# One core, gated cross-attention and FP4 feed-forward: maxima of scores over two PSUM banks, x1 rows stored and reloaded in pairs, exps before the last weight magnitude

### Which function is being tuned?

```python
# x [2, 2048, 512], ctx [2, 128, 256], 16 heads of 32, F = 1408
x = x + tanh(g_xattn[0]) * xattn(layernorm(x), ctx, ctx, Wq, bq, Wk, bk, Wv, bv, Wo, bo)
x = x + tanh(g_ffn[0]) * ffn(layernorm(x), w_gate, w_up, w_down)

def xattn(q, k, v, ...):
    qh, kh, vh = heads(q @ Wq + bq), heads(k @ Wk + bk), heads(v @ Wv + bv)
    attn = softmax(einsum('bhqd,bhkd->bhqk', qh, kh) / sqrt(32))
    return concat(einsum('bhqk,bhkd->bhqd', attn, vh)) @ Wo + bo

def ffn(x, w_gate, w_up, w_down):
    return fp4_linear(silu(fp4_linear(x, w_gate)) * fp4_linear(x, w_up), w_down)

def fp4_linear(x, w):            # blocks of 16 along the last dimension
    # scale = max|block| / 6; every value goes to the grid 0, .5, 1, 1.5, 2, 3, 4, 6
    return einsum('bsk,nk->bsn', fp4_quant_dequant(x), fp4_quant_dequant(w))
```

### What was edited?

Two PSUM banks become one tensor, and for all chunks but the last one reduction takes the maxima of two banks. `xr` is stored tile by tile between the stacking DMAs and loaded again in two halves, each after its own pair of tiles. ScalarE makes the exps of heads 0 to 3 before it takes the magnitude of the chunk's last weight unit. Apart from these, statistics, weight maxima, the load of w_down, the v product, the low part of the first q and some steps at the passage to the feed-forward layer stand at other places in the order.

```diff
@@ -63,7 +63,8 @@
         def sb(name, shape, dt, where=ctx):
             return where.enter_context(nc.sbuf_tensor(name, shape, dt))
 
-        bank = [ctx.enter_context(nc.psum_tensor(f"bank{i}", [P, 512], f32)) for i in range(8)]
+        pair = [ctx.enter_context(nc.psum_tensor(f"pair{i}", [P, 2, 512], f32)) for i in range(4)]
+        bank = [pair[i // 2][:, i % 2, :] for i in range(8)]
 
 
         ident = sb("ident", [P, P], f32)
...
@@ -149,7 +150,9 @@
         ctx_raw = qf[:, 0, :].rearrange("p (b d) -> p b d", b=B)
         ctx_t = parts2[:].bitcast(f32).rearrange("p (c k) -> p c k", c=CT)
         gu_raw = gate_up[:].rearrange("p a t n -> p (a t n)").bitcast(f32).rearrange("p (w t n) -> p w t n", w=2, t=FT)
-        dn_raw = gate_up[:].rearrange("p a t n -> p (a t n)").bitcast(f32)[:, 0:KT * F].rearrange("p (t n) -> p t n", t=KT)
+        LATE = F // 4
+        dn_raw = gate_up[:].rearrange("p a t n -> p (a t n)").bitcast(f32).rearrange(
+            "p (t s n) -> p t s n", t=KT, s=4)[:, :, :, LATE:2 * LATE]
         wq_halves = (slice(0, D // 2), slice(D // 2, D))
 
         cq = fac[:, 0:1]
...
@@ -244,24 +249,23 @@
                         sp.dma_start(ks[DK * r:DK * r + DK, g:H:G, :, :].rearrange("p h b k -> p h (b k)"),
                                      src[DK * g:DK * g + DK, :, :]).then_inc(s["ks_dma"], 16)
 
-                def stack_q(i):
-
-                    p = i % 2
-                    sp.wait_ge(s["qh_ok"], KT * (i + 1))
-                    for r in (0, 2):
-                        for g in range(G):
-                            sp.dma_start(qs[p][DK * r:DK * r + DK, g:H:G, :],
-                                         qh[DK * g:DK * g + DK, :, :]).then_inc(qs_dma[p], 16)
-                    sp.dma_start(qs[p][3 * DK:3 * DK + 2, :, :], zero.rearrange("r (o c) -> r o c", o=1)
-                                 .to_broadcast([2, H, CH])).then_inc(qs_dma[p], 16)
-                    sp.wait_ge(s["ql_ok"], KT * (i + 1))
+                def stack_rows(i, r, src):
+
                     for g in range(G):
-                        sp.dma_start(qs[p][DK:2 * DK, g:H:G, :], ql[DK * g:DK * g + DK, :, :]).then_inc(qs_dma[p], 16)
-
-                def residual(i):
+                        sp.dma_start(qs[i % 2][DK * r:DK * r + DK, g:H:G, :],
+                                     src[DK * g:DK * g + DK, :, :]).then_inc(qs_dma[i % 2], 16)
+
+                def stack_zero(i):
+                    sp.dma_start(qs[i % 2][3 * DK:3 * DK + 2, :, :], zero.rearrange("r (o c) -> r o c", o=1)
+                                 .to_broadcast([2, H, CH])).then_inc(qs_dma[i % 2], 16)
+
+                def residual(i, n):
                     if i >= 1:
-                        sp.wait_ge(s["x1_out"], 16 * TC * i)
-                    sp.dma_start(xr[:], xchunk(x_rows, row_of(i))).then_inc(s["xr_in"], 16)
+                        sp.wait_ge(x1_out[n], 32 * i)
+                    else:
+                        sp.wait_ge(s["v_ps"], 2)
+                    sp.dma_start(xr[:, 2 * n:2 * n + 2, :], xchunk(x_rows, row_of(i))[:, 2 * n:2 * n + 2, :]
+                                 ).then_inc(xr_in[n], 16)
 
                 def load_unit(w):
                     r = w.tile * P
...
@@ -273,6 +277,8 @@
 
                 def cross_unit(w):
 
+                    if not w.down and (w.tile + 1) * P > 2 * LATE and w.col == 0:
+                        sp.wait_ge(s["wred_d"], KT)
                     sp.wait_ge(s["w_lo"], w.u + 1)
                     hl = parts[w.part][:, 0:2 * w.width]
                     if w.down:
...
@@ -307,11 +311,10 @@
                     for w in in_[len(out_):]:
                         load_unit(w)
 
-                def store(i):
-                    for t in range(TC):
-                        row = row_of(i, t)
-                        sp.wait_ge(s["x1_ok"], TC * i + t + 1)
-                        sp.dma_start(x1_rows[row:row + P, :], xr[:, t, :]).then_inc(s["x1_out"], 16)
+                def store(i, t):
+                    row = row_of(i, t)
+                    sp.wait_ge(s["x1_ok"], TC * i + t + 1)
+                    sp.dma_start(x1_rows[row:row + P, :], xr[:, t, :]).then_inc(x1_out[t // 2], 16)
 
                 def body(i):
                     if i == last - 1:
...
@@ -323,9 +326,12 @@
                         sp.wait_ge(s["xt_ps"], KT * (i + 2))
                         sp.dma_start(xc[:], xchunk(x_rows, row_of(i + 2))).then_inc(x_in, 16)
                     exchange(i)
-                    if i == 0:
+                    if i == 1:
                         sp.wait_ge(s["wred_g"], 2)
-                        sp.dma_start(dn_raw, w_down.rearrange("(t p) n -> p t n", p=P)).then_inc(ld_raw[2], 16)
+                        sp.wait_ge(s["wred_u"], 2)
+                        for t in range(KT):
+                            sp.dma_start(dn_raw[:, t, :, :], w_down[t * P:(t + 1) * P, :].rearrange(
+                                "p (s n) -> p s n", s=4)).then_inc(ld_raw[2], 16)
                     p = i % 2
                     sp.wait_ge(s["nl_ok"], i + 1)
                     sp.dma_start(qs[p][3 * DK:3 * DK + 1, :, :], nh[:, :]).then_inc(s["nm_dma"], 16)
...
@@ -333,16 +339,30 @@
                     if i == 0:
                         sp.wait_ge(s["wsplit_l"], 3)
                     if i < last:
-                        stack_q(i + 1)
-                    if i == last:
+                        sp.wait_ge(s["qh_ok"], KT * (i + 2))
+                        stack_rows(i + 1, 0, qh)
+                        if i >= 1:
+                            store(i - 1, 0)
+                        stack_rows(i + 1, 2, qh)
+                        if i >= 1:
+                            store(i - 1, 1)
+                        stack_zero(i + 1)
+                        sp.wait_ge(s["ql_ok"], KT * (i + 2))
+                        stack_rows(i + 1, 1, ql)
+                    else:
                         sp.wait_ge(s["s_ps"], H * last)
                         for w in every:
                             if w.down:
                                 sp.wait_ge(w_st[w.slot], 16 * stores(w))
                         rows.load_down(sp)
+                        store(i - 1, 0)
+                        store(i - 1, 1)
                     if i >= 1:
-                        store(i - 1)
-                    residual(i)
+                        store(i - 1, 2)
+                    residual(i, 0)
+                    if i >= 1:
+                        store(i - 1, 3)
+                    residual(i, 1)
                     if i >= last - 1:
                         tiles.transposed(sp, 0, i - last + 1, i - last + 1)
 
...
@@ -352,19 +372,24 @@
                 stack_k(1, kh)
                 sp.wait_ge(s["k_l"], 1)
                 stack_k(2, kl)
-                stack_q(0)
+                stack_zero(0)
+                sp.wait_ge(s["qh_ok"], KT)
+                stack_rows(0, 0, qh)
+                stack_rows(0, 2, qh)
                 for i in range(NCH):
                     body(i)
 
                 def attended():
-                    store(last)
+                    for t in range(TC):
+                        store(last, t)
 
                 def before_load(i):
                     tile = i * P
-                    if tile == row_of(last - 1):
-                        sp.wait_ge(s["x1_out"], 16 * TC * last)
-                    if tile == row_of(last):
-                        sp.wait_ge(s["x1_out"], 16 * TC * NCH)
+                    for n in range(2):
+                        if tile == row_of(last - 1):
+                            sp.wait_ge(x1_out[n], 32 * last)
+                        if tile == row_of(last):
+                            sp.wait_ge(x1_out[n], 32 * NCH)
 
                 rows.sync(sp, attended, before_load)
 
...
@@ -470,23 +495,25 @@
                         o_low(i - 1, 1)
                     for w in before[4:5]:
                         unit_low(w)
+                    q_low(i + 1, 2)
                     if i >= 1:
                         o_low(i - 1, 2)
                         o_low(i - 1, 3)
                     for w in before[5:]:
                         unit_low(w)
-                    q_low(i + 1, 2)
                     q_low(i + 1, 3)
                     if here:
                         pool.wait_ge(s["wn_ok"], i)
                     for w in here:
                         unit_scaled(w)
-                    if i + 2 <= last:
+                    if i >= 2 and i + 2 <= last:
                         norm_stats(i + 2)
-                    else:
+                    if i == last - 1:
                         tiles.rstd(pool, 0, 0)
                     for w in here:
                         unit_back(w)
+                    if i < 2:
+                        norm_stats(i + 2)
                     if i == 0:
                         spread_weights()
                         pool.wait_ge(s["bo_ok"], 1)
...
@@ -712,15 +739,15 @@
```

(166 more changed lines are left out.)

38 lines of the change are left out of this document (19 added, 19 removed).

### Where does the old version spend its time?

The page is one execution under the profiler, slowest core; times in us unless marked ns, Lnnn a source line. Parts: engine busy times, 40 slices in busy tenths (PEclk is TensorE's granted clock), DMA queues, the critical chain, the costliest instruction groups (busy, mean ns, idle before and its releaser), DMA issues.

```text
span 1094.8 us, 18494 instructions
## 1 busy us (share of the span) xinstructions
PE 1032.8 (94%) x6384; PEld 512.9 (47%) x6384; DVE 931.3 (85%) x1988; ACT 448.2 (41%) x744; POOL 564.4 (52%) x590
## 2 busy tenths in 40 slices
PE   5979889998897998999999999999999999999997
PEld 3435445454453554444444444444444444444443
DVE  6978998797887659999989989998988999899863
ACT  3464656556655352333333333333333333333331
POOL 3275686796875443543544454354435444543532
PEclk8989999999999899999999999999999999999998
DMA  8953667676768544343343333334333332423342
GB/s 287 298 169 105 171 163 191 170 177 189 172 164 199 139 155 113 81 86 93 75 90 77 81 92 74 93 75 91 71 87 84 81 93 72 93 66 92 74 82 46
DMA packets 227676, 131.77 MB, mean 120 GB/s; under 512 B 178845, under 2 KB 193961, under 8 KB 227370
## 3 DMA queue, kind: packets, MB, share of 16 engines
q1 hardware_dynamic: 224048, 124.56, 45.4%
q10 hardware_dynamic: 3578, 6.56, 1.9%
HBM read 57.42 MB, written 19.66 MB: 70 GB/s over the span
## 4 chain that ended last, share of the span: by engine, by line
PE 70%; DVE 11%; DMA 6%; POOL 4%; SPq 3%; issue 3%; ACT 2%; ACTq 0%; DVEq 0%; POOLq 0%
PE bank L1604 40%; PE bank L1645 20%; PE bank L610 3%; DVE nm L1030 2%; DMA xr<-in_x_dram 1%; POOL xr L432 1%; PE bank L704 1%; PE bank L676 1%; DVE w_unit L1097 1%; PE bank L690 1%; DVE xr L1040 1%; DMA x_after_attention<-xr 1%; SPq L253 1%; PE bank L710 1%; PE bank L589 1%
## 5 line engine op out<-in xcount | busy, mean ns | idle before, releaser
L1604 PE MATMUL bank<-gate_up,qf 128*128 128x512 f16 (+1 forms) x2304 | 466.1, 362 | 3.2 <-DMA qf<-xhl 3.2
L1604 PEld LDWEIGHTS bank<-gate_up,qf 128*128 128x128 f16 x2304 | 225.2, 98 | 235.3 <-issue 5.3
L1645 PE MATMUL bank<-down_w,h_across 128*128 128x512 f16 x1056 | 235.2, 381 | 6.9 <-DMA h_across<-h_parts 4.8
L1562 POOL TENSOR_TENSOR h<-h,hsn 128x512 f32<-128x512 f32 (+1 forms) x96 | 93.2, 985 | 142.9 <-DVE hsn L1779 142.9
L1645 PEld LDWEIGHTS bank<-down_w,h_across 128*128 128x128 f16 x1056 | 103.6, 98 | 130.3 <-issue 8.0
L1692 ACT ACTIVATE bank<-h 128x512 f32<-128x512 f32 (+1 forms) x96 | 54.3, 566 | 231.2 <-DVE h L1750 231.2
L1570 POOL TENSOR_TENSOR h_parts<-h,h_parts 128x512 f16<-128x512 f32 (+1 forms) x96 | 101.8, 1074 | 0.0
L1030 DVE TENSOR_REDUCE nm<-bank 128x4 f32<-128x512 f32 x128 | 83.4, 685 | 20.2 <-PE bank L629 19.9
L1683 ACT CAST h_parts<-h 128x512 f16<-128x512 f32 (+1 forms) x96 | 55.9, 583 | 102.0 <-POOL h L1562 102.0
L676 PE MATMUL bank<-woh,ohl 128*128 128x512 f16 x256 | 82.0, 384 | 13.7 <-DVE xr L1040 8.4
L1400 POOL TENSOR_TENSOR xc<-xc,xs 128x512 f32<-128x512 f32 x32 | 33.9, 1058 | 108.8 <-DVE xc L1395 108.8
(11 more groups left out here) (182 smaller groups left out, 1616.3 us busy)
## 6 DMA issues: line engine op xcount, KB each, us to landing
qs<-qh SPq DMA_DIRECT2D x64, 128.0 KB
xr<-in_x_dram SPq DMA_DIRECT2D x8, 1024.0 KB, 5.2
x_after_attention<-xr SPq DMA_DIRECT2D x32, 256.0 KB, 2.8
xc<-x_after_attention SPq DMA_DIRECT2D x32, 256.0 KB, 2.9
yr<-x_after_attention SPq DMA_DIRECT2D x32, 256.0 KB, 3.0
out_dram<-yr SPq DMA_DIRECT2D x32, 256.0 KB, 2.0
xc<-in_x_dram SPq DMA_DIRECT2D x6, 1024.0 KB, 5.2
qs<-ql SPq DMA_DIRECT2D x32, 128.0 KB
```

Of the source, the lines that this page charges most:

```text
L1562: g.tensor_tensor(blocks(hb[p][:, a:b]), blocks(hb[p][:, a:b]), per_block(hsn[:, a // BLK:b // BLK], WIDE[c] // BLK), ALU.mult).then_inc(s ...
L1604: m = nc.tensor.matmul(bank[banks_of(i, c)[half]][:, 0:WIDE[c]], xt[:, a, :], w[:, kt, col:col + WIDE[c]], start=k == 0, stop=k == 3 * KT - 1)
L1645: m = mm(bank[7][:], across(ft, h), w[:, ft, :], start=ft == 0 and n == 0, stop=ft == FT - 1 and n == 2)
```

### How fast was the old version?

| | before |
|---|---|
| time, median of 3 (lowest, highest) | 1099.61 us (1096.25, 1100.5) |
| the profiled execution's own time | 1096.63 us |
| span of the profile | 1094.8 us |
| TensorE (PE) busy | 1032.8 us, 94% |
| VectorE (DVE) busy | 931.3 us, 85% |
| ScalarE (ACT) busy | 448.2 us, 41% |
| GpSimd (POOL) busy | 564.4 us, 52% |
| chain that ended last | PE 70%, DVE 11%, DMA 6%, POOL 4% |

### Did it help?

The edit hardly moved the run time (+0.44%).

The changed kernel takes 1103.52 us (median of 9 runs, 1099.27 to 1105.99) against 1099.61 us (median of 9, 1095.23 to 1101.62): a ratio of 1.0044, with a 95% interval of 1.0026 to 1.0063. It is slower by 0.4%, outside the predicted range of 1082 to 1099 us, where it was forecast to be faster. The profile of the kernel after is of its fastest execution (1099.27 us; the other eight took 1101.88 to 1105.99 us), so its span shows less of the loss than the medians do.

The account below looks back on a forecast made before the run. TensorE was taken to bound the attention, but not alone: VectorE was busy 42.8 of 46.2 us in chunk 1. Terms summed to a 9.5 us gain, giving 1090 us, between 1082 and 1099 us.

Parts of the forecast that it names:

- the paired maxima give almost nothing: Attention chunks: a pair takes about 1.13 us, some 0.5 us less VectorE per chunk, eaten by the first pair's later start.
- VectorE's work up to the last rounding stays: Output product: its 7.7 us of waits for xr shrink where statistics follow the first output, but this limits the gain: 1 us.
- Exps ahead of the last magnitude: 1 us net: Scores' 6.6 us wait for exps mostly goes, but the last rounding and the first sums come later: 1 us net gain.
- 2 us from residual rows in halves: GpSimd gains perhaps 3 of 8.17 us idle per chunk; where its weight units set the exps, 2 us over all chunks.
- 2.5 us in chunk 1: Moments with their statistics and one weight maximum leave the stretch ahead of chunk 1's first sums: 2.5 us gain.
- 1.5 us at the first feed-forward tile: The tile is quantised earlier, which takes 1.5 of the 3.2 us of waiting before its products.
- 1.5 us in chunk 0: Chunk 0 loses a weight maximum ahead of its scores: 1.5 us gain, out of 8.0 us of waits for nl.
- The strongest way to the other side: Delayed rounding and heavier stretches between sums in chunks 0 to 2 cost a microsecond in each of seven chunks: 1104 us.

### Why was the prediction wrong?

**The main cause.** The kernel became 0.4% slower because the first normalisation of the attention output was put behind a two-bank reduction of score maxima. It started 1.5 us later in each of the chunks 1 to 5 than in the same kernel with one reduction per bank. TensorE's third spread product (it lays out the reciprocals of the sums, in the bank that this normalisation has to free) stood 0.89 us for it, TensorE made no scores meanwhile, and VectorE then had none to reduce. With the pairs kept and only that normalisation moved one pair earlier the kernel took 1094.96 us, 0.4% less than the old one and 8.6 us less than the changed one at 1103.52. With one reduction per bank in their place it took 1093.77 us. Two independent ways of taking the wait out give the same time, so the late normalisation is the cause and the wide reduction itself is not. The pairs put alone into the old kernel made it 1106.64 us, 0.7% slower. There another wait grew as well: TensorE's first spread product waited 7.2 us in all for GpSimd's part of the reciprocals, against 2.0 us in the old kernel and none in the changed one.

**Step that failed: "the paired maxima give almost nothing".** The prediction put the pairs at nothing, 0.5 us of VectorE's work saved in a chunk against a start one group of scores later; they cost 8.6 us. Their durations were forecast rightly: a pair takes about 1.14 us in a row (two in 2.35 us) where two singles take 1.2. Also the trade named, a start one group of scores later, was there, 0.7 us; but it costs nothing: with four single maxima first the start was 0.72 us earlier and the end the same, because VectorE takes a pair in 1.14 us while two groups of scores come in 1.3, and so had made it good within three pairs. What was left out is the third party. The normalisations stand between the maxima, and TensorE waits for them between its scores. The diff moves two of the four places and leaves the first, behind maximum 6, which reads as unchanged; but where maxima come in pairs, "behind 6" means behind 7. In the trace before, no wait of these products for a normalisation is listed, but their weight loads already did, six times and 1.3 us in all, so there was little slack to spend.

**Why 0.9 us of waiting cost 1.3 us and more in a chunk.** Ahead of it the pair in front of the normalisation waited 0.54 us for its second bank, and behind it VectorE lacked scores for 0.19 and 0.32 us. From the maxima to the last rounding of the weight units VectorE works almost without a gap, and the chunk's first sums wait for that rounding. In chunk 4, which has no weight maxima, the maxima ended 1.32 us later and the sums started 1.47 us later. The prediction had this chain ("VectorE's work up to the last rounding stays") and used it to discount gains, but did not ask what would delay its start. Of what the normalisation's place cost in chunks 1 to 5, 6.0 us lie ahead of the first sums, and 3.2 us behind them in chunks 2 and 3, where the clock fell: TensorE began those sums at half the clock (0.58 and 0.50 granted over 2 and 3 us) and in chunk 3 took 10.98 us from there to the end, while with the normalisation moved it had 1.00 and took 9.47. The Trainium skill, page "Perfetto Trace Analysis", section "Matmul Optimizations", says that the matmul engine scales its power with its utilisation and that matmuls should therefore run back to back. The rows of chunk 3 agree, with TensorE busy for 1.16 of the 3 us ahead of the fall and for 2.08 where there was none. Those of chunk 2 don't: 1.07 of 3 us in both kernels, and 0.58 in one and 1.00 in the other. That the late normalisation took the clock is therefore not shown. The clock isn't the main cause, since the kernel with single maxima had a mean clock of 0.96 in four of these five chunks and the lowest median of all.

The Trainium skill, page "Perfetto Trace Analysis", section "Optimizing Scalar/DVE Operations", says that where VectorE isn't saturated but causes bubbles on other engines, breaking up its instructions may let work finish sooner. Here the trace agrees for the late normalisation, with VectorE at 84% of the span; but the wide reduction did not have to be broken up, only what others wait for had to go ahead of it.

**"Exps ahead of the last magnitude: 1 us net."** Half of it held: the waits of the scores for exps fell from 6.6 to 1.6 us, and the first sums now wait 6.2 us in all for the last rounding. But no gain was seen. With the last magnitude put back ahead of the exps, and nothing else, the changed kernel took 1101.18 us, 2.3 us less, in intervals that overlap. In chunk 4 the first sums then started 0.28 us earlier. The wait mostly changed its name and kept its length, since either way VectorE's chain ends last.

**"2 us from residual rows in halves."** This came in some chunks only, and by another path than the exps. GpSimd's idle time of 8.17 us in chunk 2 was put down to the load, which came 2.8 us behind the other thing that GpSimd waits for there, VectorE's normalised x. In the changed kernel that x came 2.7 us later, so GpSimd started 43.75 us into chunk 2 as before. In chunks 4 and 5 it started 3.3 and 3.2 us earlier. What that removed is TensorE's wait of 2.0 us, in chunks 5 and 6, for GpSimd's part of the reciprocals: in chunk 5 of the kernel with single maxima the maxima end 18.37 us into the chunk, against 19.76 before. No run had the loads in halves alone, so the gain is read from the traces and not measured.

**"2.5 us in chunk 1" and "1.5 us at the first feed-forward tile".** Chunk 1 gained about what was forecast: it fell from 46.2 to 44.0 us, and to 42.7 us with single maxima. The work that left it isn't all gone, however: chunk 3, which took over a weight maximum, took 45.3 and 45.6 us in the two kernels without the late normalisation, against 44.8 before. From chunk 6 to the end the changed kernel takes 782.6 us against 788.7, and its variants 784.3 to 786.0: 2.7 to 6.0 us less, around the passage to the feed-forward layer. Half of the 2.2 us at the first down product went. The wait of 3.2 us for the first tile is missing in the changed kernel's profile and 1.1 to 1.7 us in its variants, but it was 1.5 us also in the old kernel with the pairs alone, so how much of that fall comes from the earlier quantisation is not shown.

**"1.5 us in chunk 0".** It did not come. Chunk 0 took 44.8 us before and 45.4 to 47.9 us in the six kernels with the rest of the change. The wait for nl (the low row of the maxima that the second scores subtract) did fall, from 4.6 to 1.4 us in the changed kernel, but because TensorE now makes the second half of the v product in it. Where that half stood before, ahead of the chunk's first scores, TensorE now stands 3.1 us (3.1 to 3.8 us in all six kernels, and not at all in the two with the old order). In the changed kernel the granted clock was 0.50 in the 4 us from there, against 1.00 in the kernel before, and the stretch from the first of the second scores to the chunk's end, which took over a weight maximum, grew from 14.1 to 15.5 us. No run put these moves back one by one, so their shares stay open.

**The sum.** Without the normalisation's wait the change gives 4.6 to 5.3 us (ratios 0.9958 and 0.9952), where 9.5 were forecast, so even the rest of the sum was sized at about double. Chunk 0 and the late magnitude are the terms that gave nothing. The strongest way to the other side was given as 1104 us, close to what was measured, but by the late rounding and the heavier stretches between the sums. Heavier stretches there are (1.5 us in chunk 0, 1.1 us in chunk 1), but these moves lie also in the kernels that are faster than before. What it named is not what made the time, and that its number fits is luck.

### What carries over to other kernels?

When instructions of an in-order engine are merged, look at what stands between them and who waits for it. A wide instruction is as late as its last input, and everything behind it is later by its whole length; put the small result that another engine needs ahead of it, into the gap where the engine waits for the wide one's last input. And before a named wait is counted as a gain, look for the second one behind it, and for what the rest of the change does to that one: a shorter wait for exps turned into a longer one for the rounding, and in one chunk an earlier load was of no use because the normalised rows came later.

### What did the runs show of the hardware?

A VectorE reduction over two adjacent PSUM banks (128x1024 f32, one instruction) takes 1.22 us alone and 1.14 us from start to start in a row, against 0.69 and 0.60 us for one bank, so merging two saved about 0.06 us of 1.20. The Trainium skill, page "Perfetto Trace Analysis", section "Optimizing Scalar/DVE Operations", states about 125 ns of access overhead for VectorE on PSUM for each instruction. The rows show half of that as what a merge saves here.

The granted clock fell to 0.50 for about 3 us after TensorE had been busy for 1.16 of 3.0 us. But it came and went between kernels that differ little, with the same work ahead of it. In chunk 4 with single maxima the first sums start 33.63 us into the chunk (the 3 us ahead of them, then the 3 us from them on; the clock stands ahead of the DMA share):

```profile
248.43:251.43 3.00, 1.07 (x3) 0.19 (x3) 2.74 (x6) 3.00 (x6) 2.76 (x3) 0.89 0.76 190
251.43:254.43 3.00, 3.00 (x40) 1.61 (x40) 1.57 (x4) 0.83 (x2) 1.06 (x1) 0.54 0.70 163
```

Where only two normalisations stood elsewhere, they start at 33.64 us:

```profile
247.07:250.07 3.00, 1.07 (x4) 0.20 (x3) 2.74 (x6) 3.00 (x6) 2.75 (x3) 1.00 0.66 175
250.07:253.07 3.00, 3.00 (x48) 1.53 (x52) 2.44 (x4) 1.54 (x4) 1.06 (x1) 1.00 0.84 204
```

TensorE had been busy for 1.07 of 3 us in both, and the chunk took 44.42 us in the first and 43.10 in the second: one such fall was worth 1.3 us.
